# Conditioned attention: GpSimd's steps dealt out by half heads, row stores on SyncE's queue, one GpSimd addition a half head in the last iterations

## The diff under test

It does these things:

- In the bare iterations POOL adds slabs 2 and 3 and no more; PE's chain_sum multiplies two slabs there, DVE's and POOL's, by root_s: four more matmuls of 256 columns a half head. What ACT waits for before it overwrites a slab follows from that.
- In the bare iterations ACT issues the four stores of the weighted sums (att_scratch) after the exponentials of step 4 of a head; SP issues them in the others.
- POOL's other steps move to other places of the 32: the two halves of a normalization, the residual, the operand of the output projection, and the finish of a row tile, which is cut in two for the second tile. PE's output projection of the second row tile starts and ends half a step later.
- SP issues the stores of the result's rows and not POOL. The loads of the operands and of the gain are spread over more steps.
- The mean is subtracted where the rows are scaled, so power() has one POOL instruction less; two small transfers at the start are replaced by an increment of a semaphore.

```diff
     PROJECTED[4 * _fill - 6, "mid"] = [(_fill, 0, 4, 6), (_fill, 1, 0, 2)]
     PROJECTED[4 * _fill - 6, "end"] = [(_fill, 1, 2, 6)]
-PROJECTED[29, "end"] = [(9, 0, 0, 6)]
-PROJECTED[30, "mid"] = [(9, 1, 0, 3)]
-PROJECTED[30, "end"] = [(9, 1, 3, 6)]
+PROJECTED[30, "mid"] = [(9, 0, 0, 4)]
+PROJECTED[30, "end"] = [(9, 0, 4, 6), (9, 1, 0, 2)]
+PROJECTED[31, "mid"] = [(9, 1, 2, 6)]
 EVACUATED = {2: 4, 3: 8, 4: 12, 5: 16, 6: 20, 7: 23, 8: 27, 9: 31}
 NEXT_TURNED = {24: 0, 28: 1}
...
 OUT_SCALE_STEP = {31: 0}
-OUT_FINISH_LATE = {3: 0, 11: 1}
+OUT_FINISH_LATE = {3: (0, 0, 2), 11: (1, 0, 1), 15: (1, 1, 2)}
+OUT_FINISH_BARE = {3: (0, 0, 2), 11: (1, 0, 2)}
 OUT_SCALE_LATE = {7: 1}
-RESIDUAL_STEP = {12: 0, 27: 1}
-NORM_SCALE_STEP = {15: 0, 20: 1}
-NORM_GAIN_STEP = {16: 0, 24: 1}
-OUT_NORM_STEP = {19: 0, 20: 1}
-OUT_LOW_STEP = {23: 0, 27: 1}
-OUT_HIGH_STEP = {22: 0, 25: 1}
+RESIDUAL_STEP = {3: 0, 27: 1}
+NORM_SCALE_STEP = {11: 0, 19: 1}
+NORM_GAIN_STEP = {15: 0, 23: 1}
+OUT_NORM_STEP = {20: 0, 27: 1}
+OUT_LOW_STEP = {23: 0, 28: 1}
+OUT_HIGH_STEP = {22: 0, 28: 1}
 RESIDUAL_BARE = {15: 0, 16: 1}
-OUT_NORM_BARE = {19: 0, 20: 1}
-OUT_HIGH_BARE = {21: 0, 22: 1}
-OUT_LOW_BARE = {23: 0, 24: 1}
+OUT_NORM_BARE = {19: 0, 23: 1}
+OUT_HIGH_BARE = {21: 0, 25: 1}
+OUT_LOW_BARE = {23: 0, 27: 1}
 V_STORE_STEP = {22: 0, 25: 1}
 RECIP_STEP = 9
 RECIP_STORE_STEP = 10
-RESIDUAL_LOAD_STEP = 1
-OUT_LOAD_STEP = 14
+RESIDUAL_LOAD_STEP = 0
+OUT_LOAD_STEP = {14: 0, 18: 1}
+GAIN_LOAD_STEP = 22
+Y_STORE_STEP = {6: 0, 22: 1}
...
                                  part[:, :, s].rearrange("b t c n -> (b t) c n").to_broadcast([32, DC, 128])
                                  ).then_inc(scale_in[a], 16)
+
+            def store_y(pair, a):
+
+                sp.wait_ge(out_pool, 10 * pair + 5 * a + 5 + ONE)
+                sp.dma_start(out_pairs[bass.ds(pair, 1), a].rearrange("b p d -> (b p) d"), y_t[:, a, :]).then_inc(y_out[a], 16)
             def load_residual(pair, a):
...
                             need(sp, st_ready, 16 * u)
                             load_stacks(u + 3, (s + 3) % 4)
-                        if k == 4 and not (first and s == 0) and not (last and s > 0):
+                        if k == 4 and not (first and s == 0) and (tiles or (gather and s == 0) or (last and s == 0)):
                             store_att(u - 1, (s + 3) % 4)
                         if k == 4 and not (last and s > 0):
...
                         elif k == 7 and not (first and s == 0):
                             store_sums(u - 1, (s + 3) % 4)
+                        if outs and late and not last and step in Y_STORE_STEP:
+                            store_y(pair - 1, Y_STORE_STEP[step])
+                        if last and step in LATE_STORE_STEP:
+                            store_y(*LATE_STORE_STEP[step])
                         if outs and step == RESIDUAL_LOAD_STEP:
                             for a in range(2):
...
                                 load_att(pair, a)
                                 load_scale(pair, a)
-                        if last and step == 5:
+                        if last and step == 10:
                             sp.wait_ge(out_pool, 10 * pair + ONE)
...
                         if last and step in PRE_LOAD_STEP:
                             load_pre(PRE_LOAD_STEP[step])
-                        if outs and step == OUT_LOAD_STEP and not last:
+                        if outs and step in OUT_LOAD_STEP and not last:
+                            a = OUT_LOAD_STEP[step]
+                            if a == 0:
+
+                                sp.wait_ge(rcp_out, 16 * i + ONE)
+                            load_att(pair, a)
+                            load_scale(pair, a)
+                        if outs and step == GAIN_LOAD_STEP and not last:
                             sp.wait_ge(out_pool, 10 * pair + ONE)
                             load_gain(go_s, go_in, pair)
-
-                            sp.wait_ge(rcp_out, 16 * i + ONE)
-                            for a in range(2):
-                                load_att(pair, a)
-                                load_scale(pair, a)
                         if tiles:
                             fill = TAKEN_AT.get(step - 1)
...
                     need(pe, s_taken, v)
-                pe.wait_ge(pair_added, 16 * g + 4 * s + 2 * h + 2)
-                for e in range(4):
-                    mm = pe.matmul(ps_s[HD * e:HD * e + HD, 0:QW], root_s[:], p_of(s, near)[:, SUM_SLOT[h], e * QW:(e + 1) * QW],
-                                   start=(h == 0), stop=(h == 1))
+                slabs = [SUM_SLOT[h]] if near else [SUM_SLOT[h] - 2, SUM_SLOT[h]]
+                for n, slab in enumerate(slabs):
+                    if near:
+                        pe.wait_ge(pair_added, 16 * g + 4 * s + 2 * h + 2)
+                    elif n == 0:
+                        pe.wait_ge(slab_added, 8 * g + 2 * s + h + 1)
+                    else:
+                        pe.wait_ge(pair_added, 8 * g + 2 * s + 2 * FIRST_BARE + h + 1)
+                    for e in range(4):
+                        mm = pe.matmul(ps_s[HD * e:HD * e + HD, 0:QW], root_s[:], p_of(s, near)[:, slab, e * QW:(e + 1) * QW],
+                                       start=(h == 0 and n == 0), stop=(h == 1 and slab == SUM_SLOT[1]))
                 mm.then_inc(sum_done, 1)
...
                 nc.scalar.activation(o_stage[:, s % 2, 0:QW], ps_o[:, 0:QW], ACT.Copy).then_inc(o_taken, 1)
+            def store_att(v, s):
+
+                act.wait_ge(o_taken, v + 1)
+                for e in range(4):
+                    nc.scalar.dma_start(att_heads[bass.ds(v, 1), e].rearrange("v d n -> (v d) n"),
+                                        o_stage[HD * e:HD * e + HD, s % 2, 0:QW]).then_inc(att_out[s % 2], 16)
+
             def take_sums(v, s):
...
                 nc.scalar.activation(oT_s[:, t % 2, 0, 0:DC - 1], att_t[:, t % 2, 0:DC - 1], ACT.Copy).then_inc(pre_high, 1)
-            def exps(i, step, paired, tiles, behind):
+            def exps(i, step, paired, tiles, behind, chained):
                 n, k = 64 * i + 2 * step, step % 8
                 half, v = k // 4, 4 * i + step // 8 - behind
                 freed, count = {0: (slab_added, 2 * v + half + 1), 1: (pair_added, 4 * v + 2 * half + 2),
                                 2: (pair_added, 4 * v + 2 * half + 1), 3: (sum_done, 2 * v + half + 1)}[k % 4 if paired else 3]
+                if paired and not chained and k % 4 == 1:
+                    freed, count = sum_done, 2 * v + half + 1
+                elif paired and not chained and k % 4 == 2:
+                    freed, count = pair_added, 2 * v + 2 * FIRST_BARE + half + 1
                 for e in range(2):
...
                         act.wait_ge(tile_mm, 8 * PAIRS)
-                    exps(i, step, paired, tiles, 1 if tiles or (joining and s == 0) else 2)
+                    exps(i, step, paired, tiles, 1 if tiles or (joining and s == 0) else 2, tiles or (joining and s < 2))
                     if more and step - 1 in NEXT_TURNED:
                         tile_high(i + LEAD + 1, NEXT_TURNED[step - 1])
...
                     if k == (6 if not last or s == 0 else 2) and not (first and s == 0):
                         take_sums(4 * i + s - 1, (s + 3) % 4)
+                    if k == 4 and mode == "bare" and not (joining and s == 0):
+                        store_att(4 * i + s - 1, (s + 3) % 4)
                     if fill in (2, 3, 4, 5):
                         tile_high(i + LEAD, fill)
...
             for a in range(2):
-                G.dma_start(mark_d[a], ident[0:1, 0:16]).then_inc(y_out[a], 16)
+                pool.sem_inc(y_out[a], 16)
             def power(mv, std, chain):
                 G.tensor_tensor(std[:, 1:2], mv[:, 1:2], eps_s[:, 0:1], ALU.add)
-                G.tensor_tensor(std[:, 0:1], zero_s[:, 0:1], mv[:, 0:1], ALU.subtract)
                 pool.drain()
                 G.tensor_tensor(std[:, 1:2], std[:, 1:2], minus_half[:, 0:1], ALU.pow).then_inc(chain, 1)
...
                 need(pool, tile_mm, 8 * (pair - 1) + a + 1)
                 power(mv_t[:, a, :], std_t[:, a, :], ln_pool)
-                G.tensor_scalar(h_tile[:, a, :], x_tile[:, a, :], std_t[:, a, 0:1], std_t[:, a, 1:2], ALU.add, ALU.mult
+                G.tensor_scalar(h_tile[:, a, :], x_tile[:, a, :], mv_t[:, a, 0:1], std_t[:, a, 1:2], ALU.subtract, ALU.mult
                                 ).then_inc(ln_pool, 1)
...
                 power(omv_t[:, a, :], ostd_t[:, a, :], out_pool)
                 y = y_t[:, a, :]
-                G.tensor_scalar(y, h1_t[:, a, :], ostd_t[:, a, 0:1], ostd_t[:, a, 1:2], ALU.add, ALU.mult
+                G.tensor_scalar(y, h1_t[:, a, :], omv_t[:, a, 0:1], ostd_t[:, a, 1:2], ALU.subtract, ALU.mult
                                 ).then_inc(out_pool, 1)
                 pool.wait_ge(out_pool, count + 2)
...
                 G.tensor_tensor(y, y, go_s[:, 0, :], ALU.mult).then_inc(out_pool, 1)
```

(52 more changed lines are left out.)

## The computation

```python
def _sln(h, w, ln_g, ln_b, Wg, bg, Wb, bb):
    mu = jnp.mean(h, axis=-1, keepdims=True)
    var = jnp.mean((h - mu) ** 2, axis=-1, keepdims=True)
    ln = (h - mu) / jnp.sqrt(var + EPS) * ln_g + ln_b
    return (w @ Wg.T + bg)[:, None, :] * ln + (w @ Wb.T + bb)[:, None, :]

h = _sln(hidden, w, ...)
qkv = (h @ Wqkv.T + bqkv).reshape(B, N, num_heads, hd, 3)
q, k, v = (jnp.moveaxis(qkv[..., j], 2, 1) for j in range(3))
att = jax.nn.softmax(jnp.einsum('bhqd,bhkd->bhqk', q, k), axis=-1) / D ** 0.5
out = jnp.moveaxis(jnp.einsum('bhqk,bhkd->bhqd', att, v), 1, 2).reshape(B, N, D)
h1 = out @ Wp.T + bp + hidden
return _sln(h1, w, ...) + h1
```

## The kernel as it stood

| | before |
|---|---|
| time, median of 3 runs | 1387.65 us (1386.5 to 1388.15) |
| profiled execution: time | 1391.84 us |
| profiled execution: span | 1390.2 us |
| PE busy in the span | 1294.5 us (93%) |
| DVE busy | 1065.7 us (77%) |
| ACT busy | 702.4 us (51%) |
| POOL busy | 1062.6 us (76%) |
| chain that ended last | PE 39%, POOL 27%, issue 17%, POOLq 6%, DVE 6% |
| granted PE clock, mean | 0.97 |

### Profiler output for the unedited kernel

The page is one execution under the profiler, slowest core; times in us unless marked ns, Lnnn a source line. Parts: engine busy times, 40 slices in busy tenths (PEclk is TensorE's granted clock), DMA queues, the critical chain, the costliest instruction groups (busy, mean ns, idle before and its releaser), DMA issues.

```text
span 1390.2 us, 33206 instructions
## 1 busy us (share of the span) xinstructions
PE 1294.5 (93%) x9988; PEld 904.0 (65%) x9988; DVE 1065.7 (77%) x1754; ACT 702.4 (51%) x1374; POOL 1062.6 (76%) x755
## 2 busy tenths in 40 slices
PE   7898999999999999999999999999989898989993
PEld 4897676767676767676776767677545555555562
DVE  5345788888888888787888878787968788887535
ACT  4221355555565556455555556555545555555341
POOL 1444176767676799899898999997897989898845
PEclk9899899999999999999999999999999999999997
DMA  7578534443444545446454635437453434243321
GB/s 245 144 209 228 126 94 115 116 115 107 106 122 109 150 116 162 105 144 152 125 148 114 174 93 159 105 116 159 123 134 84 116 84 113 83 114 92 89 55 64
DMA packets 216708, 174.13 MB, mean 125 GB/s; under 512 B 105493, under 2 KB 186517, under 8 KB 216633
## 3 DMA queue, kind: packets, MB, share of 16 engines
q1 hardware_dynamic: 214456, 166.83, 45.0%
q0 software_dynamic: 1984, 6.29, 1.2%
q10 hardware_dynamic: 192, 0.07, 0.0%
HBM read 113.29 MB, written 58.51 MB: 124 GB/s over the span
## 4 chain that ended last, share of the span: by engine, by line
PE 39%; POOL 27%; issue 17%; POOLq 6%; DVE 6%; DMA 2%; SPq 1%; ACT 1%; DVEq 1%; ACTq 0%
POOL p L1658 15%; PE ps_o L852 7%; PE ps_st L835 6%; PE ps_a L821 5%; PE ps_w L784 4%; PE ps_w L726 4%; POOLq L1513 4%; PE ps_st L784 3%; DVE half_max L1367 2%; PE ps_s L865 2%; POOL y_t L1568 2%; POOL p_far L1658 2%; POOLq L1515 2%; POOL y_t L1570 1%; POOL h_tile L1531 1%
## 5 line engine op out<-in xcount | busy, mean ns | idle before, releaser
L1130 ACT ACTIVATE p<-ps_st 128x512 f32<-128x512 f32 x864 | 485.8, 599 | 434.4 <-PE ps_st L835 395.4
L1658 POOL TENSOR_TENSOR p<-p 128x1024 f32<-128x1024 f32 x208 | 532.0, 2558 | 144.2 <-PE ps_o L852 133.7
L1367 DVE TENSOR_REDUCE half_max<-ps_a 128x1 f32<-128x512 f32 x729 | 483.5, 684 | 120.6 <-PE ps_a L821 116.8
L835 PE MATMUL ps_st<-q_stack,k_stack 98*128 98x512 f32 x1024 | 419.1, 411 | 8.5 <-ACT p L1130 3.5
L821 PE MATMUL ps_a<-k_stack,q_stack 96*128 96x512 f32 x729 | 310.2, 428 | 15.0 <-DVE half_max L1367 11.9
L835 PEld LDWEIGHTS ps_st<-q_stack,k_stack 98*128 98x128 f32 x1024 | 197.6, 193 | 70.3 <-ACT p L1130 39.8
L852 PE MATMUL ps_o<-p,v_head 128*32 128x256 f32 x3456 | 210.7, 384 | 0.0
L821 PEld LDWEIGHTS ps_a<-k_stack,q_stack 96*128 96x128 f32 x729 | 139.9, 193 | 94.5 <-issue 40.3
L1367 DVE TENSOR_REDUCE half_max<-ps_st 128x1 f32<-128x512 f32 x231 | 158.3, 685 | 29.3 <-PE ps_st L821 28.8
L784 PEld LDWEIGHTS ps_w<-hT_s,wqkv_s 128*128 128x128 f32 x1056 | 157.5, 190 | 20.2
L852 PEld LDWEIGHTS ps_o<-p,v_head 128*32 128x32 f32 x3456 | 110.9, 111 | 79.3 <-issue 7.2
(11 more groups left out here) (201 smaller groups left out, 1433.6 us busy)
## 6 DMA issues: line engine op xcount, KB each, us to landing
qk_scratch<-qkT_s SPq DMA_DIRECT2D x108, 256.0 KB, 2.4
q_stack<-qk_scratch SPq DMA_DIRECT2D x192, 128.0 KB, 2.6
k_stack<-qk_scratch SPq DMA_DIRECT2D x192, 128.0 KB, 2.8
x_tile<-in_x SPq DMA_DIRECT2D x34, 256.0 KB, 4.9
gq_s<-gain_bias_scratch SPq DMA_DIRECT2D x16, 512.0 KB, 4.2
v_scratch<-v_parts SPq DMA_DIRECT2D x32, 256.0 KB, 3.5
v_head<-v_scratch SPq DMA_DIRECT2D x64, 128.0 KB, 2.1
att_scratch<-o_stage SPq DMA_DIRECT2D x240, 32.0 KB, 1.5
```

The costliest lines, as they stand in the source:

```text
L835: pe.matmul(ps_st[:, (ST_BANK_WIDE if wide else ST_BANK)[2 * k + e], :], k_stack[0:98, s, k * 128:(k + 1) * 128], q_stack[0:98, s, e * 512 ...
L1130: nc.scalar.activation(p_of(step // 8, tiles)[:, k, e * 512:(e + 1) * 512], ps_st[:, (ST_BANK_WIDE if tiles else ST_BANK)[2 * k + e], :], ...
L1367: V.tensor_reduce(half_max[:, s % 2, item:item + 1], A_BANK[bank], AX.X, ALU.max).then_inc(a_used, 1)
L1658: G.tensor_tensor(p[:, 4 * h + 3, :], p[:, 4 * h + 2 - j % 2, :], p[:, 4 * h + 3, :], ALU.add).then_inc(pair_added, 1)
```

## Expected

PE was taken to bound iterations 4 to 10, and POOL's additions to hold PE up in 11 to 14; -22 + 15.5 - 7 = -13.5 us, with about 4 us more from 4 to 10, gave -17.5 us: 1371 us, range 1361 to 1383.

## On the chip

Change in run time: -1.5%.

The changed kernel takes 1366.93 us (median of 4 runs, 1366.11 to 1368.86) against 1387.63 us before. The ratio is 0.985, with a 95% interval of 0.9835 to 0.9865, so the kernel is 1.5% or 20.7 us faster. The profiled execution has a span of 1367.0 us.

A forecast was written before the change was run, and what follows sets the result against it.

The forecast's parts named there:

- the stretch from iteration 11 on: Iterations 11 to 14: 22 us of idle time gone, 15.5 us of products added, 7 us from the clock, together -13.5 us.
- Idle time that goes in iterations 11 to 14: Iterations 11 to 14: without POOL's second addition, 22 of PE's 29.8 us idle go; POOL falls from 251 to about 170 us.
- Price of the added products: Iterations 11 to 14: one more group of products a half head on PE, 0.48 us each, 32 groups costing 15.5 us.
- Clock: Iterations 11 to 14: fewer gaps, so the clock falls less often; 0.04 of 283 us is 11 us, 7 taken.
- Iterations 4 to 10: PE busy 494.3 of 507 us; steadier dealing of POOL's work should recover about 4 of the 12.7 us left.
- The start and the tail taken as even: Everything outside iterations 4 to 14, with the start and the tail: no gain or loss expected.
- The other side, ACT held up by issuing stores, 30 us: ACT's 1.86 us a head of stores delays exponentials: 16 heads cost 30 us, about 1400 us; slower by over 0.2%: 0.07.

## Looking back

### Why the prediction was right, and where its steps missed

The main cause of the gain of 20.7 us is POOL's second addition, which stood on the path of the iterations that project no new tiles. With that one part undone in the changed kernel it took 1388.85 us against 1366.93 us, which is the time before; with that part alone in the kernel before, the time fell from 1388.5 us (the kernel before, timed beside it) to 1373.8 us. PE's waits for POOL's additions, 19.1 us between 1000 and 1290 us of the kernel before, are gone from the changed one. The forecast named this cause and gave 1371 us with a range of 1361 to 1383.

That its sum came within about 4 us is in part luck, as terms missed in both directions. In the profiles the stretch from iteration 11 on gave 11 us more than forecast (15.6 + 9.1 us against 13.5), iterations 4 to 10 gave 0.6 us where it had 4, and the start and the iterations before 4 lost 2.1 us where it had nothing.

**Idle time that goes in iterations 11 to 14: right.** The forecast took 22 of PE's 29.8 idle us in iterations 11 to 14 as gone. DVE takes one reciprocal an iteration, and the time between two of them serves as the length of an interval. Between the reciprocals of iterations 11 and 14 PE's idle time (interval less busy) fell from 23.2 to 6.1 us. That is 5.7 us an iteration, where the forecast has 5.5. POOL's busy time fell there from 188.5 to 132.6 us, or 18.6 us an iteration, where the forecast has about 20.

**Price of the added products: a little high.** The forecast took 0.48 us for each added group of four products. Both groups of a half head run together behind the weighted sums, and sixteen records take 0.86 us on the chain of waits at full clock, so one group costs 0.43 us:

```profile
1079.65 1.86 PE ps_o L869 x32
1081.51 0.86 PE ps_s L889 x16
```

**Clock: right in kind, too small.** The forecast took back 7 of 11 us for four iterations. All of it came back, as these windows between reciprocals show, three of the kernel before and three of the one after (us, busy us of PE, its weight loads, DVE, ACT and POOL, then the clock, the share of the DMA engines and GB/s):

```profile
1001.33:1073.97 72.64, 64.11 (x478) 37.63 (x476) 57.53 (x93) 37.48 (x75) 62.03 (x39) 0.95 0.41 107
1073.97:1144.11 70.14, 62.53 (x477) 37.68 (x476) 58.44 (x92) 37.81 (x75) 63.16 (x39) 0.98 0.37 102
1144.11:1214.44 70.33, 63.23 (x478) 38.00 (x476) 59.43 (x93) 37.80 (x75) 63.35 (x39) 0.95 0.38 98
```

```profile
1002.85:1069.10 66.25, 63.84 (x542) 38.68 (x540) 56.05 (x93) 37.14 (x75) 44.45 (x27) 1.00 0.47 123
1069.10:1134.80 65.70, 63.82 (x542) 38.63 (x540) 56.11 (x92) 37.18 (x75) 44.11 (x27) 1.00 0.39 106
1134.80:1200.39 65.59, 63.80 (x542) 38.65 (x540) 55.97 (x93) 37.08 (x75) 44.07 (x27) 1.00 0.39 105
```

As an estimate from these rows, that is worth 72.6 x 0.05 + 70.1 x 0.02 + 70.3 x 0.05 = 8.6 us in three iterations. A stop of PE is what the rows show ahead of a fall. Here are two neighbouring windows of the kernel before; PE stood 3.5 us for POOL from 1227.9 to 1231.4 us, across their border, and in the second the clock was 0.59, so TensorE ran for the larger part at 1.2 GHz and not at 2.4:

```profile
1222.41:1230.39 7.98, 5.39 (x45) 2.87 (x43) 6.40 (x9) 4.27 (x9) 7.12 (x5) 1.00 0.58 157
1230.39:1238.36 7.97, 6.95 (x23) 5.03 (x24) 4.53 (x8) 3.84 (x7) 7.89 (x5) 0.59 0.82 181
```

The sum closes: 24 groups x 0.43 = 10.3 us added, 8.6 us given back by the clock, so PE's busy time should grow by 1.7 us; it grew from 189.9 to 191.5 us. With 17.1 us of idle time gone the three iterations are 15.6 us shorter (213.1 to 197.5). Prorated from four iterations to three, the forecast had 10.

**Iterations 4 to 10: wrong.** The forecast said that the steadier dealing of POOL's steps would give back 4 us there. The six intervals from iteration 5 to 11 changed by 1.0 us. The step that failed is that the new form of the row scaling wasn't priced: the change saves one small instruction in power(), but it makes the scaling subtract and multiply, which takes 2.08 us where add and multiply takes 0.77 us. The four more expensive scalings of an iteration, two of h_tile and two of y_t, are 5.2 us more of POOL's time, and POOL's busy time in an interval rose from 71.4 to 75.0 us. With the form of before and all else as changed, the six intervals took 451.0 instead of 459.5 us and the kernel 1355.4 us. With h_tile alone scaled by add and multiply they took 453.6 us, in one run (1355.3 us in all), so most of the price there is h_tile's. So the rest of the change does pay there, about 9.5 us in six intervals (460.5 to 451.0), more than the forecast gave it, and the slow form took nearly all of that away. How much of the 9.5 us is the order of the steps and how much is SP's storing of the rows wasn't separated. In one such interval PE was busy 75.47 of 77.56 us, which read like a bound, and 1.6 of the 2.1 us that were left could still be had. The Trainium skill (Trainium Kernel Development and Optimization, Performance Expectations) says that "matmul busy time (the `TensorMatrix` row) is a bad metric for how close a kernel is to roofline, because matmuls are pipelined". These runs show only that the small rest was worth reading, not how far PE is from its best.

**The start and the tail taken as even: wrong in both.** The first reciprocal came 2.8 us later (251.5 us; 248.7 before), since POOL's row scaling is on the path of the first projections: PE's wait for h_tile there grew from 2.0 to 5.7 us. With add and multiply that wait is 1.9 us and the reciprocal came at 247.3 us, which is back at the 246.9 to 248.7 us of the kernels that have the start of before. The stretch from iteration 14 on, in contrast, is 9.1 us shorter. In the kernel before SP's queue issued nothing for 11.5 us in iteration 15, behind a wait for POOL, the sums' stores stood behind it, and DVE stood 8.21 us. In the profiles, moving the one load five steps back in the kernel before is worth 5.0 us from there on, leaving out POOL's addition 8.9 us by itself, and the whole change, which has both, 9.1 us. So these gains overlap. The load's wait for POOL falls from 11.5 us to 2.0, 8.7 and 2.9 us in these kernels. The addition also takes away PE's waits for POOL of 3.5 and 1.3 us in the interval before the last reciprocal, where the clock was 0.96 and becomes 1.00. How the 9.1 us split between the two wasn't separated.

**The other side, ACT held up by issuing stores, 30 us: it didn't happen.** ACT's queue does take the time, 1.85 us for the four stores of this head, and the next exponentials follow them:

```profile
1136.71 1.85 ACTq L1133 DMA_DIRECT2D att_scratch<-o_stage  x4
1137.93 1.93 PE L869 MATMUL ps_o<-p_far,v_head 128*32 128x256 f32 x32
1138.73 1.08 ACT L1165 ACTIVATE p_far<-ps_st 128x512 f32<-128x512 f32 x2 [1.58 <-issue]
1141.51 1.09 ACT L1165 ACTIVATE p_far<-ps_st 128x512 f32<-128x512 f32 x2 [1.70 <-PE ps_st L852]
```

Of ACT's 1.58 us without work about half, 0.8 us, lies beside the weighted sums on PE (1137.93 to 1139.86 us), where the forecast expected all of it; the rest lies ahead of them. It still held up nothing: ACT waited 1.70 us for PE right after, and among PE's waits from 1000 to 1290 us there is none for ACT any more (2.0 us before). With the stores back on SP the three intervals from iteration 11 to 14 take 198.2 us and with ACT's they take 197.5 us. The stores land in 1.6 us from either queue. The Trainium skill (DMA: Bandwidth & Descriptors, Issuing engines are not separate DMA queues) says that starting transfers from several engines saves only the time that the sequencer takes to start them; the trace agrees, with 1.6 us to landing from both. The time that this saved SP is hardly seen in the whole: the kernel takes 0.9857 of the time of the one before with the stores on SP and 0.985 with them on ACT, and the intervals overlap.

**What the parts make together.** In its profile the kernel before with POOL's addition left out has only half of the gain in iterations 11 to 14 (213.1 to 205.3 us). In that kernel PE waited 3.7 us for the row maxima and the clock stood at 0.98, 0.95 and 1.00, which is 4.9 us (69.0 x 0.02 + 70.2 x 0.05). In the changed kernel the wait is 0.8 us and the clock 1.00, and the difference, 2.9 + 4.9 = 7.8 us, is the other half. It may not be lost in every execution: one of that kernel's four took 1367.4 us, as little as with the whole change, and the other three 1373.6 to 1374.7; only one of the three was traced. In these three intervals ACT's stores are not what relieved the queue, since with the stores back on SP the wait is at most 0.9 us and the clock 1.00. Whether it is the loads spread over more steps, the row stores or POOL's order stays open.

### What to carry to other kernels

When a change rewrites an instruction on its way, read the form anew: one small instruction saved can cost more in the large one beside it. An engine at 97% busy can still give back some of the rest, and an engine that is off the path most of the time sets the time where its result is awaited. In a queue that issues in program order, a load that waits for a late engine holds up every store behind it, so look at which wait stands ahead of what.

### What the runs showed of the hardware that was not expected

- On POOL, a 128x512 f32 tensor_scalar of subtract then multiply took 2.08 us, and of add then multiply 0.77 us, with two per-partition scalars from one tensor or from two. The whole kernel takes 1366.9 us with the first and 1355.4 us with the second, the small extra instruction included.
- In iterations 11 to 14, intervals in which PE's longest wait was 1.5 to 3.5 us had a mean granted clock of 0.95 to 0.98 (part of the time at 1.2 GHz), and those of the changed kernel, whose longest wait is 0.9 us, had 1.00 (2.4 GHz). With a longest wait of 1.2 us one interval had 0.98 (the last bare one with the stores back on SP) and the four between the reciprocals of iterations 6 and 10 of the kernel before had 1.00. As an estimate from the rows, the clock was worth 8.6 us of the 15.6 us gained.
- After a stop of 2.1 us in the kernel before with one addition left out, the next products of the scores took 0.63 us each where they took 0.40 us at full clock.
